# A vision tower on one core: the PSUM slot ring, the work on the side engines, and the order of PE inside a scan step

## The chip, the core and the metric

The kernel runs on one core of a Trainium2 chip. The core has five engines that run at the same time and wait for each other by semaphores: TensorE (PE, matrix products into PSUM), VectorE (DVE), ScalarE (ACT), GpSimd (POOL) and SyncE (SP, which here only starts transfers). The metric is the time of one launch on the device, in microseconds (us); lower is better.

## The reference

`h = layernorm(h + part(h))` is applied four times behind a first map `h = tok(x)`, to 2048 tokens (32 sequences of 64) of 64 features. The change touches only `tok` and the first part, a two-way selective scan (Mamba):

```python
# tok: 2048 x 64 points, 32 Gaussian components, plus an obstacle term
lp = -0.5 * |x - mean_c|^2 / g^2 - 2 * log(g) - log(2 pi)
V  = 1500 * obstacle(x) + logsumexp(lp, over 32 components) - log(32)
# scan: 128 channels, 16 states n
x, z = split(h @ W_in.T);  x = silu(x)
dt_r, Bm, Cm = split(x @ W_xproj.T);  dt = softplus(dt_r @ W_dt.T + b_dt)
h_n[l] = exp(dt[l] * A_n) * h_n[l-1] + (dt * x)[l] * Bm[l, n]     # forward; the same backward
y[l]   = sum_n h_n[l] * Cm[l, n] + D * x[l]
y = concat(y_f * silu(z), y_b * silu(z));  y = y * sigmoid(...mean of y...);  out = y @ W_out.T
```

A feed-forward part with 16 routed experts, an attention and a mixture of experts follow. Their code is the same before and after.

## The kernel before

**Memory.** `arena` is one large tensor in SBUF of which most others (`exps`, `logmax`, `u`, `delta`, `du`, `dA`, `planes`, `table`) are views. PSUM (`ps`) has eight banks, used in pairs: four slots in the first stage; in the scan banks 0 to 3 are two slots and banks 4 to 7 hold the two sums y, forward and backward.

**Stage 1, 32 blocks of likelihoods.** For block k PE writes log densities into a slot (`likelihoods`, L771, two products of 512 columns), DVE takes the maximum (L1187), ACT copies it as a rounded high part (`split_max`, L477), DVE makes the low part (L1193), PE subtracts both (`take_max`, L782, four products), ACT takes the exponential (L483), POOL adds its two halves (`fold_exps`, L364) and DVE sums (`total`, L1183). `ORDER` says which slot a unit has: its place in the list modulo 4. `free(unit)` makes PE wait until the unit four places earlier in the list has been consumed. Three units are no blocks and stand in the list too: `"V"` (transposes of V, the result of `tok`, first half of the tokens), `"x"` (its projection), `"dbl"` and `"dt"` (the projections that give B, C and dt). PE's program is written by block number: take_max(k), then perhaps such a unit, then likelihoods(k + 3). So the list has places that the program does not walk one by one: behind "V" the product of block k + 3 is issued right behind take_max(k), but waits for the exponential of this same block k.

Beside this, ACT and DVE work on the obstacle term in eight pieces for each quarter of the tokens (`obstacle_part`), POOL spreads the selection matrix `sel` (four casts, L405), adds a shared matrix to the experts' `table` (eight pieces, `add_shared`, L376), and sums parts of the obstacle term. SP waits for all eight pieces of `table` before it starts 64 transfers of routed weights (`wsel`, L331), which the feed-forward part needs.

**Stage 2, 32 scan steps.** Step k is half k // 16 of the tokens, state k % 16. PE spreads row n of B (`next_B`, L835) over a slot; DVE multiplies by `du` (L1267), in place, and runs two scans over the slot (L1276, `scanned0` forward and `scanned1` backward) with decays that ACT makes (L651) once the scan before has released `dA`. PE spreads row n of C (`next_C`) over the other slot, which needs both scans of the step before; ACT copies it (L658); POOL multiplies the states by it (L421, one for each direction, `hC_ready0`, `hC_ready1`); PE adds the result to y with an identity (`accumulate`, L850; at steps 0 and 16 also the D term, L846). In one step PE's program is: C(k), an extra product for the second half of the tokens (`second_half`: "V", x, z, B/C, dt), sum 0 of step k - 1, B(k + 1), sum 1 of step k - 1. The extra product goes into the slot that C(k) has just left, so it waits for ACT's copy, and B(k + 1) waits until ACT has copied the extra result out (`taken`). ACT finds these extras in its own `second_half` (L555 to L600): x and z are copied first and get their silu some steps later.

**Stage 3**, everything behind y, about 264 us.

## Time and profile before

| | us |
|---|---|
| median of three runs | 581.25 |
| lowest, highest | 579.87, 585.4 |
| the profiled execution: its own time | 587.89 |
| the profiled execution: first to last instruction (span) | 586.1 |

```profile
PE 448.3 (76%) x1786; PEld 219.8 (38%) x1786; DVE 408.3 (70%) x494; ACT 273.1 (47%) x361; POOL 237.2 (40%) x136
PE   3987778568968878888778579998786379999920
DVE  5699956786868999999999554114437734555565
PEclk9899997859979988999999855559555559999975
```

The first line is the busy time of each engine and its share of the span. The other three cut the span into 40 slices of 14.65 us; a digit is the busy share in tenths, and in the last line the clock granted to PE (9: full, 2.4 GHz; 5: half, 1.2 GHz). Stage 1 is slices 1 to 8, the scan 9 to 22, stage 3 the rest. No engine is busy all the time, so what is worth something has to be read stage by stage.

### The profile page before, as it was taken

To read this page: it belongs to the slowest core of one execution; us is meant where nothing else is said; L and a number is where in the kernel's file an instruction comes from. 1 tells how busy PE (TensorE), PEld (TensorE's weight loads), DVE (VectorE), ACT (ScalarE), POOL (GpSimd) and SP (SyncE) were. 2 spreads that over 40 slices of the span, in tenths; PEclk is the share of its full clock that TensorE was granted. 3 is DMA by queue.
4 is the path that set the end of the run, shared out by engine and by line. 5 is a ranking of instruction groups with operands and counts; after the bars stand their busy time and mean duration, and the time that the engine had idled before them with its cause. 6 is when DMAs were issued, how large, how long until landed. Compare 5 with 4: busy or idle time off the path is not lost.

```text
span 586.1 us, 5681 instructions
## 1 busy us (share of the span) xinstructions
PE 448.3 (76%) x1786; PEld 219.8 (38%) x1786; DVE 408.3 (70%) x494; ACT 273.1 (47%) x361; POOL 237.2 (40%) x136
## 2 busy tenths in 40 slices
PE   3987778568968878888778579998786379999920
PEld 1433333223323323333223276687565332222220
DVE  5699956786868999999999554114437734555565
ACT  2556574863758857355555013103322135556421
POOL 2486964593757899588888501000020000000000
PEclk9899997859979988999999855559555559999975
DMA  5831000222222220000000300000000000000001
GB/s 173 318 71 46 0 2 27 63 64 70 64 64 70 63 66 25 0 1 0 1 1 1 72 0 1 1 1 1 0 1 0 1 1 0 1 1 1 0 0 36
DMA packets 26674, 19.16 MB, mean 33 GB/s; under 512 B 6503, under 2 KB 24344, under 8 KB 26264
## 3 DMA queue, kind: packets, MB, share of 16 engines
q1 hardware_dynamic: 26360, 18.31, 10.5%
q10 hardware_dynamic: 288, 0.52, 0.2%
q8 instruction: 14, 0.23, 0.2%
q14 instruction: 12, 0.10, 0.1%
HBM read 9.39 MB, written 0.52 MB: 17 GB/s over the span
## 4 chain that ended last, share of the span: by engine, by line
PE 43%; DVE 31%; ACT 12%; issue 7%; POOL 5%; DMA 1%; SPq 0%; DVEq 0%; POOLq 0%; ACTq 0%
DVE arena L1276 6%; PE ps L1082 6%; PE ps L1064 5%; DVE scanbufs L1276 5%; ACT arena L651 4%; DVE ps L1267 4%; PE ps L850 4%; POOL arena L364 2%; PE ps L960 2%; PE ps L942 2%; DVE arena L1187 2%; PE ps L964 2%; PE ps L771 2%; PE ps L1071 2%; ACT scanbufs L658 2%
## 5 line engine op out<-in xcount | busy, mean ns | idle before, releaser
L651 ACT ACTIVATE arena<-arena,Aneg 128x1008 f32<-128x1008 f32 x64 | 71.4, 1133 | 51.7 <-DVE arena L1276 28.5
L421 POOL TENSOR_TENSOR arena<-scanbufs 128x1024 f32<-128x1024 f32 x32 | 76.8, 2422 | 22.0 <-ACT scanbufs L658 9.7
L1276 DVE TENSOR_TENSOR_SCAN scanbufs<-arena,ps 128x1024 f32<-128x1024 f32 x32 | 71.4, 2274 | 1.7 <-issue 1.2
L1276 DVE TENSOR_TENSOR_SCAN arena<-arena,ps 128x1024 f32<-128x1024 f32 x32 | 71.4, 2274 | 0.8 <-DVE ps L1267 0.2
L1415 DVE TENSOR_TENSOR arena<-arena,ps 128x512 f32<-128x512 f32 x64 | 41.1, 684 | 38.3 <-PE ps L1071 38.3
L835 PE MATMUL ps<-arena,sel 96*128 96x512 bf16 x128 | 40.7, 402 | 32.2 <-DVE scanbufs L1276 12.3
L850 PE MATMUL ps<-arena,ident 128*128 128x512 f32 x128 | 63.6, 620 | 2.2 <-POOL arena L421 2.2
L364 POOL TENSOR_TENSOR arena<-arena 128x512 f32<-128x512 f32 x32 | 41.6, 1303 | 40.8 <-ACT arena L483 40.7
L740 ACT ACTIVATE arena<-ps,b 128x512 f32<-128x512 f32 x64 | 40.5, 684 | 36.8 <-PE ps L1064 36.8
L771 PE MATMUL ps<-arena,scanbufs 64*128 64x512 f32 x128 | 39.6, 705 | 17.4 <-DMA scanbufs<-centered 9.3
L1267 DVE TENSOR_TENSOR ps<-ps,arena 128x1024 f32<-128x1024 f32 x32 | 38.9, 1215 | 15.0 <-PE ps L835 15.0
L421 POOL TENSOR_TENSOR h<-scanbufs,arena 128x1024 f32<-128x1024 f32 x16 | 37.7, 2358 | 26.4 <-issue 14.9
L782 PE MATMUL ps<-max_parts,minus_ident 128*128 128x512 f32 x128 | 39.7, 436 | 9.8 <-DVE max_parts L1193 9.8
L483 ACT ACTIVATE arena<-ps 128x1024 f32<-128x1024 f32 x32 | 32.5, 1016 | 19.0 <-PE ps L782 18.6
L1187 DVE TENSOR_REDUCE arena<-ps 128x32 f32<-128x1024 f32 x32 | 38.8, 1213 | 3.1 <-PE ps L771 3.1
L835 PEld LDWEIGHTS ps<-arena,sel 96*128 96x128 bf16 x128 | 11.1, 100 | 76.1 <-issue 60.9
L658 ACT ACTIVATE scanbufs<-ps 128x1024 f32<-128x1024 f32 x32 | 32.3, 1010 | 13.6 <-PE ps L835 13.5
L421 POOL TENSOR_TENSOR centered<-scanbufs,arena 128x1024 f32<-128x1024 f32 x16 | 37.8, 2361 | 0.0
L782 PEld LDWEIGHTS ps<-max_parts,minus_ident 128*128 128x128 f32 x128 | 23.4, 204 | 37.4 <-DVE max_parts L1193 29.7
L1064 PE MATMUL ps<-xs,w 64*128 64x512 f32 x128 | 35.7, 636 | 2.0 <-DVE arena L1408 2.0
L1082 PE MATMUL ps<-arena,w 128*64 128x512 f32 x128 | 34.9, 618 | 0.0
L850 PEld LDWEIGHTS ps<-arena,ident 128*128 128x128 f32 x128 | 24.2, 195 | 27.8 <-issue 19.4
(212 smaller groups left out, 699.4 us busy)
## 6 DMA issues: line engine op xcount, KB each, us to landing
wsel<-arena SPq DMA_DIRECT2D x64, 128.0 KB, 2.2
arena<-in_WrT SPq DMA_DIRECT2D x1, 2048.0 KB, 9.5
scanbufs<-in_points SPq DMA_DIRECT2D x6, 256.0 KB, 4.7
w<-in_w SPq DMA_DIRECT2D x3, 512.0 KB, 4.9
arena<-in_compact SPq DMA_DIRECT2D x4, 256.0 KB, 4.2
arena<-in_x SPq DMA_DIRECT2D x1, 1024.0 KB, 4.9
scanbufs<-in_points ACTq DMA_DIRECT2D x2, 256.0 KB, 3.7
scanbufs<-centered SPq DMA_DIRECT2D x16, 32.0 KB, 1.9
```

Of the source, the lines that this page charges most:

```text
L364: pool.tensor_tensor(folded[k % 3], exps[k % 3][:, :, 0:C // 2], exps[k % 3][:, :, C // 2:C], ALU.add)\
L421: pool.tensor_tensor(hC[d][k % 2], Ccopy[k % 2], hs[d][k % 2], ALU.mult)\
L651: act.activation(dA[d].rearrange("p (b l) -> p b l", l=L)[:, :, lo:lo + L - 1], dl[:, :, lo:lo + L - 1], ACT.Exp, scale=Aneg[:, d, n:n + 1 ...
L771: mm = pe.matmul(slot(k)[:, b * BANK:(b + 1) * BANK], features[u][r, tile * P:(tile + 1) * P], blockdiag[r, u].rearrange("p t c -> p (t c) ...
L782: mm = pe.matmul(slot(k)[:, b * BANK:(b + 1) * BANK], minus_ident[:], part[k % 2][:, 16 * b:16 * b + 16].unsqueeze(2).broadcast_to([P, 16, ...
L835: mm = pe.matmul(slot[:, q * BANK:(q + 1) * BANK], sel[:, row, :], planes[:, half * HALF + q * BANK:half * HALF + (q + 1) * BANK], start=T ...
L850: mm = pe.matmul(ps[:, 4 + 2 * d + q, :], ident[:], hC[d][k % 2][:, q * BANK:(q + 1) * BANK], start=False, stop=False, skip_group_check=True)
L1064: pe.matmul(ps[:, n % 4, :], w1[r, n % E, :], xs[r, n // E * BANK:(n // E + 1) * BANK], start=True, stop=True).then_inc(sem("z_done"), 1)
L1082: pe.matmul(ps[D * (e % 2):D * (e % 2) + D, 6 + c % 2, :], w2[:, e, :], hg[:, n % 4, :], start=False, stop=(e >= E - 2), skip_group_check= ...
L1187: dve.tensor_reduce(block_rows(logmax, k), slot(k).rearrange("p (t c) -> p t c", c=C), AX_X, ALU.max)\
L1267: event(dve.tensor_tensor(dBu_slot(k), dBu_slot(k), du[:, HALF_TOKENS[k // NS]], ALU.mult), "dBu_ready", k + 1)
L1276: dve.tensor_tensor_scan(o, a, x, 0.0, ALU.mult, ALU.add).then_inc(sem(f"scanned{d}"), 1)
```

## The change

Its parts:

1. `ORDER` gets "dbl" and "dt" at its end, without a hole, and PE walks it unit by unit: the consumer of the unit at place i, then `issue` of the unit at place i + 3. ACT and DVE take "dbl" and "dt" at blocks 31 and 32 instead of 28 to 31.
2. The obstacle term is done every seven blocks instead of eight and so ends inside the loop.
3. `sel` is spread by ACT, eight casts of 512 columns at the odd blocks 9 to 23, instead of four casts of 1024 on POOL.
4. POOL adds three pieces of `table` inside the loop (blocks 13, 16, 19), two behind it and three in scan steps 2, 4 and 6, instead of eight at odd blocks 11 to 25.
5. In a scan step PE's order becomes C(k), sum 0, extra product, sum 1, B(k + 1).
6. The extras for the second half of the tokens: silu of x and z straight out of PSUM, the table load ahead of the wait; B/C and dt in quarters, one for each of the steps 3, 4, 5 and 6; z at steps 8 and 12; the rest of the chain moves up by one to three steps.

```diff
-        ORDER = list(range(24)) + ["V"] + [24, 25, "x"] + [26, 27, 28, "dbl"] + [29, 30, 31, None, "dt"]
+        ORDER = list(range(24)) + ["V", 24, 25, "x"] + list(range(26, BLOCKS)) + ["dbl", "dt"]
...
-            for k in range(BLOCKS):
-                take_max(k)
...
-                if k + 3 < BLOCKS:
-                    likelihoods(k + 3)
...
+            for unit, later in itertools.zip_longest(ORDER, ORDER[3:]):
+                if unit in range(BLOCKS):
+                    take_max(unit)
+                if later is not None:
+                    issue(later)
...
-                if 11 <= k < 27 and k % 2:
...
-                    add_shared(k // 2 - 5)
-                if k in (6, 8, 28, 30):
...
-                    pool.tensor_copy(sel[:, rows_], sel32[:, rows_].unsqueeze(2).broadcast_to([96, 8, P]))\
...
+                if k in (13, 16, 19):
+                    add_shared((13, 16, 19).index(k))
+            add_shared(3)
+            add_shared(4)
...
+                if k in (2, 4, 6):
+                    add_shared(k // 2 + 4)
-                if k == 11:
+                if k == 10:
...
-                if k == 13:
+                if k == 12:
...
                 if k == 2:
-                    act.wait_ge(sem("x_projected"), 2)
-                    act.activation(half_of(u, 1), dBu_slot(k + 1), ACT.Copy).then_inc(sem("kept"), 1)
...
+                    silu(at, half_of(u, 1), "u_ready", "x_projected", 2)
+                if k in (3, 4):
+                    q = slice((k - 3) * BANK, (k - 2) * BANK)
+                    act.wait_ge(sem("dbl_done"), k - 1)
+                    act.activation(rest[1][0:96, q], at[0:96, 0:BANK], ACT.Copy).then_inc(sem("kept"), 1)
...
+                if 9 <= k < 25 and k % 2:
...
+                    act.activation(sel[:, rows_], sel32[:, rows_].unsqueeze(2).broadcast_to([96, 4, P]), ACT.Copy)\
...
-            taken = {1: ("VT_ready", 2), 2: ("kept", 1), 3: ("kept", 2), 4: ("kept", 3), 6: ("kept", 4),
-                     7: ("kept", 5)}
+            taken = {1: ("VT_ready", 2), 2: ("u_ready", 2), 3: ("kept", 1), 4: ("kept", 2), 5: ("kept", 3), 6: ("kept", 4),
+                     8: ("z1_ready", 1), 12: ("z0_ready", 1)}
...
             for k in range(1, 2 * NS):
                 next_C(k)
+                accumulate(0, k - 1)
                 second_half(k)
-                accumulate(0, k - 1)
+                accumulate(1, k - 1)
                 if k + 1 < 2 * NS:
                     next_B(k + 1)
-                accumulate(1, k - 1)
...
+                if k == 5:
+                    plane_rest(1, 1, rest[1])
                 if k == 8:
-                    plane_rest(1, 1, rest[1])
-                if k == 12:
```

Three places of the changed order follow. Line numbers of after are some lines off those of before: L771, L782, L807 become L778, L789, L814; L835, L846, L850, L791, L799 become L829, L840, L844, L798, L806.

PE before, end of stage 1, from the product of block 27 on (scanbufs: a block's product; minus_ident: its take_max, of blocks 25 to 30; WxT: "dbl"; WdT: "dt"):

```order
L771 MATMUL ps<-arena,scanbufs 128x512 x2
L782 MATMUL ps<-max_parts,minus_ident 128x512 x4
L771 MATMUL ps<-arena,scanbufs 128x512 x2
L782 MATMUL ps<-max_parts,minus_ident 128x512 x4
L807 MATMUL ps<-arena,WxT 96x512 x2
L771 MATMUL ps<-arena,scanbufs 128x512 x2
L782 MATMUL ps<-max_parts,minus_ident 128x512 x4
L771 MATMUL ps<-arena,scanbufs 128x512 x2
L782 MATMUL ps<-max_parts,minus_ident 128x512 x4
L771 MATMUL ps<-arena,scanbufs 128x512 x2
L782 MATMUL ps<-max_parts,minus_ident 128x512 x8
L807 MATMUL ps<-arena,WdT 128x512 x2
```

PE after, the same place, from the products of blocks 27 and 28 on (take_max of blocks 26 to 31):

```order
L778 MATMUL ps<-arena,scanbufs 128x512 x4
L789 MATMUL ps<-max_parts,minus_ident 128x512 x4
L778 MATMUL ps<-arena,scanbufs 128x512 x2
L789 MATMUL ps<-max_parts,minus_ident 128x512 x4
L778 MATMUL ps<-arena,scanbufs 128x512 x2
L789 MATMUL ps<-max_parts,minus_ident 128x512 x4
L778 MATMUL ps<-arena,scanbufs 128x512 x2
L789 MATMUL ps<-max_parts,minus_ident 128x512 x4
L814 MATMUL ps<-arena,WxT 96x512 x2
L789 MATMUL ps<-max_parts,minus_ident 128x512 x4
L814 MATMUL ps<-arena,WdT 128x512 x2
L789 MATMUL ps<-max_parts,minus_ident 128x512 x4
```

Before, the product of block 28 stands between take_max 25 and 26; now one take_max lies between an exponential and the product that waits for it, and both projections are issued behind the last block's product.

PE before, the scan from B(0) to the extra product of step 2 (sel: B or C; ident,arena 64x128: the transposes of V; diagD and ident: a sum; WinT: x):

```order
L835 MATMUL ps<-arena,sel 128x512 x8
L791 MATMUL ps<-ident,arena 64x128 x8
L846 MATMUL ps<-arena,diagD 128x512 x2
L850 MATMUL ps<-arena,ident 128x512 x2
L835 MATMUL ps<-arena,sel 128x512 x2
L846 MATMUL ps<-arena,diagD 128x512 x2
L850 MATMUL ps<-arena,ident 128x512 x2
L835 MATMUL ps<-arena,sel 128x512 x2
L799 MATMUL ps<-squares,WinT 128x512 x2
```

PE after, the same place:

```order
L829 MATMUL ps<-arena,sel 128x512 x8
L840 MATMUL ps<-arena,diagD 128x512 x2
L844 MATMUL ps<-arena,ident 128x512 x2
L798 MATMUL ps<-ident,arena 64x128 x8
L840 MATMUL ps<-arena,diagD 128x512 x2
L844 MATMUL ps<-arena,ident 128x512 x2
L829 MATMUL ps<-arena,sel 128x512 x4
L844 MATMUL ps<-h,ident 128x512 x2
L806 MATMUL ps<-squares,WinT 128x512 x2
```

B(2) stood behind the first sum and now stands behind both; C(2) follows it at once, and a sum stands between C and the extra product.

ACT before, end of stage 1 (L477: split_max, L483: exponential, L632: dt, L530 and L534: softplus, L542: a plane of B/C, L505, L509: obstacle, L514: logarithm of the sums):

```order
L542 ACTIVATE arena<-centered 64x1024
L477 ACTIVATE max_parts<-arena 128x32
L483 ACTIVATE arena<-ps 128x1024
L505 ACTIVATE arena<-arena 128x512
L632 ACTIVATE arena<-ps,bdt 128x1024
L483 ACTIVATE arena<-ps 128x1024
L530 ACTIVATE arena<-arena 128x1024
L534 ACTIVATE arena<-arena 128x1024
L542 ACTIVATE arena<-centered 32x1024
L509 ACTIVATE arena<-arena 128x512
```

ACT after, the same place, from split_max of block 31 on (L474, L480, L597, L527, L531, L539, L511 are the same work):

```order
L474 ACTIVATE max_parts<-arena 128x32
L539 ACTIVATE arena<-ps 96x1024
L480 ACTIVATE arena<-ps 128x1024
L539 ACTIVATE arena<-centered 64x1024
L597 ACTIVATE arena<-ps,bdt 128x1024
L480 ACTIVATE arena<-ps 128x1024
L527 ACTIVATE arena<-arena 128x1024
L531 ACTIVATE arena<-arena 128x1024
L539 ACTIVATE arena<-centered 32x1024
L511 ACTIVATE arena<-arena 128x512
```

Two planes that lay ahead of block 31 now lie behind its split_max; the obstacle work is gone from here.

## Rows read from the trace of the kernel before

**Rows 1.** Windows by stage: us; PE, PEld, DVE, ACT, POOL busy; clock; DMA
```profile
27.00:72.15 45.15, 36.12 (x136) 16.03 (x134) 43.61 (x58) 28.42 (x54) 35.25 (x30) 1.00 0.16 41
72.15:110.58 38.43, 29.79 (x100) 14.71 (x101) 24.31 (x36) 22.62 (x37) 19.42 (x16) 0.87 0.09 25
...
118.29:229.55 111.26, 88.01 (x224) 35.28 (x224) 94.33 (x50) 74.11 (x72) 82.82 (x37) 0.88 0.22 63
229.55:322.00 92.45, 76.87 (x199) 30.22 (x198) 91.76 (x51) 50.04 (x47) 72.96 (x32) 0.98 0.00 1
```

**Rows 2.** Timeline of DVE: start, us; products 0, 1, 2, 6, 7, 16, 31
```profile
118.29 1.23 DVE L1267 TENSOR_TENSOR ps<-ps,arena 128x1024 f32<-128x1024 f32 x1
...
123.94 1.21 DVE L1267 TENSOR_TENSOR ps<-ps,arena 128x1024 f32<-128x1024 f32 x1
...
133.89 1.23 DVE L1267 TENSOR_TENSOR ps<-ps,arena 128x1024 f32<-128x1024 f32 x1 [4.24 <-PE ps L835]
...
161.48 1.21 DVE L1267 TENSOR_TENSOR ps<-ps,arena 128x1024 f32<-128x1024 f32 x1
...
172.68 1.23 DVE L1267 TENSOR_TENSOR ps<-ps,arena 128x1024 f32<-128x1024 f32 x1 [4.31 <-PE ps L835]
...
229.55 1.23 DVE L1267 TENSOR_TENSOR ps<-ps,arena 128x1024 f32<-128x1024 f32 x1
...
318.95 1.21 DVE L1267 TENSOR_TENSOR ps<-ps,arena 128x1024 f32<-128x1024 f32 x1
```

**Rows 3.** Timeline of PE, blocks 21 to 31 [idle before <-releaser]
```profile
72.15 1.91 PE L782 MATMUL ps<-max_parts,minus_ident 128*128 128x512 f32 x4 [1.93 <-DVE max_parts L1193]
73.99 2.40 PE L791 MATMUL ps<-ident,arena 128*64 128x128 f32 x16
...
101.46 1.13 PE L771 MATMUL ps<-arena,scanbufs 64*128 64x512 f32 x4 [1.11 <-ACT arena L483]
...
104.77 1.13 PE L771 MATMUL ps<-arena,scanbufs 64*128 64x512 f32 x4 [1.11 <-ACT arena L483]
...
110.58 0.70 PE L782 MATMUL ps<-max_parts,minus_ident 128*128 128x512 f32 x2 [0.53 <-DVE max_parts L1193]
```

**Rows 4.** Timeline of ACT, dt of the first half, one of its last passes
```profile
111.63 1.10 ACT L632 ACTIVATE arena<-ps,bdt 128x1024 f32<-128x1024 f32 x1
```

**Rows 5.** DVE beside POOL: L1193 in a window, L1215 (ns min/median/max), L1200
```profile
27.00:72.00 45.00, 9.32 (x17) 1.00 0.16 41
...
L1215 DVE TENSOR_SCALAR diagD<-ident,Dcol x2: 273/1302/2331, 40.1 to 44.2; 128x128 f32<-128x128 f32 x2
...
209.64 2.80 DVE L1200 TENSOR_TENSOR arena<-arena 32x1024 f32<-32x1024 f32 x1
```

**Rows 6.** Groups by line with forms apart, POOL's additions to the weight table
```profile
L376 POOL TENSOR_TENSOR arena<-arena,WsT 128x512 f32<-128x512 f32 x8 | 10.6, 1325 | 0.0
```

**Rows 7.** Timelines of PE, POOL, ACT in step 12, whose product starts at 204.02
```profile
204.25 0.59 PE L835 MATMUL ps<-arena,sel 96*128 96x512 bf16 x2 [1.09 <-DVE arena L1276]
204.68 1.88 PE L850 MATMUL ps<-h,ident 128*128 128x512 f32 x4
...
204.37 2.37 POOL L421 TENSOR_TENSOR centered<-scanbufs,arena 128x1024 f32<-128x1024 f32 x1
...
205.18 1.00 ACT L658 ACTIVATE scanbufs<-ps 128x1024 f32<-128x1024 f32 x1
```

**Rows 8.** Timeline of PE in scan step 1
```profile
124.17 1.01 PE L835 MATMUL ps<-arena,sel 96*128 96x512 bf16 x2 [2.47 <-DVE scanbufs L1276]
126.29 2.88 PE L791 MATMUL ps<-ident,arena 128*64 128x128 f32 x16 [1.11 <-ACT scanbufs L658]
```

**Rows 9.** Timeline of ACT, a table load of scan step 5
```profile
159.02 1.28 ACT L547 ACT_TABLE_LOAD   x1
```

**Rows 10.** Timelines of SP's queue and of PE, weight loads and their first reader
```profile
96.13 126.85 SPq L331 DMA_DIRECT2D wsel<-arena  x64
...
341.84 13.89 PE L942 MATMUL ps<-WoutT,arena 128*128 128x64 f32 x64 [3.06 <-DVE arena L1291]
```

146 lines of the change are left out of this document (65 added, 81 removed).

## The prediction

> **What bounds the kernel.** I cut the span into stages first and looked for the engine that is nearly always busy [rows 1]. Up to block 21 that is DVE: 43.61 of 45.15 us. From 72.15 to 110.58 nobody is (PE 29.79, DVE 24.31, ACT 22.62 of 38.43): a chain of short waits. In scan steps 0 to 15 DVE has 94.33 of 111.26 us, in the later steps 91.76 of 92.45. So the late steps show the floor: from product 16 to product 31, 318.95 - 229.55 = 89.4 us, lie 15 steps and four passes of 1.23 in which DVE takes the first half of y, which leaves 84.4/15 = 5.63 us a step; step 0 took 5.65 (118.29 to 123.94) [rows 2]. Sixteen steps at 5.625 are 90.0; steps 0 to 15 took 229.55 - 118.29 = 111.26 [rows 2]. Excess 21.3 us, of which about 2.8 is work that DVE has to do anyway (two remainders of planes, `plane_rest`). The late blocks show their wait directly: the product of a block starts 3.31 us behind the last one (101.46 and 104.77) and waits 1.11 us for ACT's exponential [rows 3], where a maximum, a sum and a low part are some 1.9 us of DVE. Stage 3 is not touched.
>
> All times below are on the profiled execution, 587.89 us (span 586.1); the median of the runs, 581.25, is 0.989 of it.
>
> **Part 1, the ring.** I walked PE, ACT and DVE through units 21 to "dt" in the new order, with durations from the trace: product 1.06, take_max 1.06, exponential 1.0 started 1.17 behind its take_max, maximum 1.14, split and low part 0.5, transposes of V 2.3 (2.40 less the overlap [rows 3]), "dbl" and "dt" 1.72 each, silu with its two table loads 3.6. take_max 21 stays at 72.15, the transposes start at 74.0 [rows 3]. take_max 22 is now ahead of product 24, so take_max 24 comes at 82.05 (before 84.94). The silu of x still holds ACT from 81.8 to 85.4: take_max 25 at 85.9, 26 at 89.7, 27 at 91.8, 28 at 94.0, 29 at 96.1, "dbl" 97.2, 30 at 98.95, "dt" 100.0, take_max 31 at 101.75. Before it was 110.58 [rows 3]: 8.8 us earlier. Behind it ACT has the second plane, dt, the exponential, and two passes of softplus, five of 1.0 to 1.1 us [rows 4], then DVE two products of the size of those of the scan [rows 2], 1.25 each with the step between them: the scan opens at 109.3, 7.5 us behind take_max 31; before 118.29 - 110.58 = 7.7. The tail is as long as before, although two planes moved into it, because take_max 31 now finds split_max done and ACT runs without a gap. **-9.0 us**. Lower bound, with one more wait of 1.1 us in each of seven blocks: -1.3; upper, with none left at all: -12.
>
> **Parts 2, 3, 4 in stage 1.** DVE loses time to POOL. L1193 needs 0.17 to 0.19 us alone and took 9.32 for 17, an excess of 6.3; L1215 took 2.33 against 0.27, while POOL ran a cast and a fold back to back [rows 5]. With single rows of that kind about 11 us were lost from 27 to 72. POOL was busy 35.25 us there [rows 1], and 6.0 of it leaves (three additions of 1.3 [rows 6], two casts of 1.03). In proportion -1.9; the casts and additions were also what made folds late, so I take **-2.5**, between 0 and -6. ACT's eight casts are some 0.6 each (half of a 1.0 pass over 1024 columns); ACT is busy 28.42 of 45.15 [rows 1] and most of it hides: **+0.5**, at worst +3.
> Behind the loop two additions of 1.3 run on POOL just where DVE makes delta and du, with two SBUF inputs. Nearest row: L1200 of 1.2 us took 2.80 beside POOL [rows 5]. **+1.3**, between 0 and +2.6.
> The Trainium skill, "SBUF — State Buffer", "SBUF: two separate sides", states that DVE with two SBUF inputs and POOL exclude each other for a whole instruction. By it the sum would take the full +2.6 there, and nothing in the scans, which read one input from PSUM.
>
> **Parts 5 and 6, step by step.** T is the start of a step's product; an undisturbed step has C at T+0.23, sum 0 from T+0.66 to T+2.37 (four pieces 0.43 apart), ACT's copy of C until T+2.2, POOL's second product until T+2.72 [rows 7]. With the new order sum 1 then ends at T+4.4, B(k+1) at T+4.9, the next product could start at T+5.1: 0.5 us to spare. A quarter projection (0.86) fits: T+5.6. A half one (1.06) makes 0.2 late.
> Step 1: C at half speed, then D term and sum 0, 8 pieces, the first three at 0.86, since PE ran at half speed from 124.17 to about 127.4 (C 1.01 against 0.59, transposes 2.88 against 2.40) [rows 3, 7, 8]; transposes 2.3, D term and sum 1 3.44, B 0.45: product 2 at T+12.15 instead of 9.95 (123.94 to 133.89) [rows 2]: **+2.2**. In exchange C(2) follows at once: step 2 is 5.65, was 8.46 (-2.8). Step 3 waits for a late copy of C behind silu (ACT's exponentials until T+2.2, copy T+3.3, then quarter, sum 1, B): 6.5, was 6.74 (-0.2). Step 4 -1.1. Step 5 +1.4: its remainder of a plane moves here. Step 6: 5.63, was 11.2 (172.68 - 161.48 [rows 2]; the copy of C waited for a silu between two table loads of 1.28 [rows 9], and a whole B/C product followed at half clock): -5.6. Step 7 -1.8, step 8 +0.5, steps 9 to 11 as before. Steps 12 to 14: POOL's extra 2.37 holds hC, and B now stands behind the sums that want it: -1.6 + 0.3, since the remainder of step 12 is gone. Step 15 -0.3. Sum **-9.0**. Lower bound: the +2.2 and 1.1 us in each of the three steps that wait, nothing from step 6: -2; upper: all excess but the planes, -18.
> **Half clock.** PE fell to half speed in some places of the scan for about 3.5 us. A sum is 1.7 then 3.4, and B behind both sums has 0.5 to spare, not 2.2. One or two dips more on the path: **+1.0**, between 0 and +4.
> **SP.** `table` is complete after scan step 6, about 161; 64 transfers of 126.85/64 = 1.98 us end at 288, their reader starts at 341.84 [rows 10], some 323 after: **0**. The cover is 35 us.
>
> **Sum.** -9.0 - 2.5 + 0.5 + 1.3 - 9.0 + 1.0 = -17.7. 587.89 - 17.7 = 570.2; times 0.989: **563.7 us**.
>
> **Rivals.**
> A, only one of the two big terms comes (the late blocks stay one exponential per block because ACT's own order, with silu at block 24, holds them; or the scan's excess only moves, because B waits for POOL behind both sums): -8.7, (587.89 - 8.7) x 0.989 = 572.8. For it: ACT stands in every link of both. Against: the scan's worst step has a named cause that is gone. 0.18.
> B, no change: the ring walk and the scan both only shift waits. PE, ACT and DVE would each have to find a new wait of 17 us where they are 60 to 85% busy. 581, 0.05.
> C, slower: B behind both sums at half clock. C, two sums and B are 8.6 us then, with hand-overs 9.0 against 5.625: +3.4 a step. Six such steps more than today eat the gain, ten give 563.7 + 34 = 598. For it: the clock was 0.88 in steps 0 to 15 [rows 1]. Against: 0.98 later, at the same load, and dips ended by themselves. 0.05.
> D, all hidden costs nothing and every excess goes, the ring's -12 and the scan's -13 or more: -25, 556.7. 0.10. The forecast itself: 0.62, 558 to 569.
>
> **Numbers.** Range: the forecast, most of A and of D: 556 to 574. A measurement of this kernel tells about 1% from no change, 575.4 to 587.1. Faster: forecast, D, A but its edge: 0.87; same: B and the edge of A: 0.08; slower 0.05.
>
> **What would show it.** Right: take_max 31 near 100 and the first product of the scan near 107; L1193's 17 rows at 6 to 7 us; step 1 over 11 us, step 6 and 7 at 5.6; step 12 over 6.5; DVE over 90% busy from step 2 on. Wrong: late blocks still 3.3 us apart; POOL's additions in steps 2, 4 and 6 pushing B; steps after 17 above 5.7, which would be the half clock on the path.

## The result

The changed kernel takes 555.84 us (median of four executions, 549.07 to 562.7), the kernel before beside it 582.66. The forecast was 563.7 us with a range of 556 to 574. The executions of the kernel after stand in two groups: with those of its second measurement, five of ten are at 549 to 552 us and five at 561 to 565, and none is near the median that lies between them. The ratio of the two medians is 0.954, that of the quick group alone to the kernel before 0.943 [0.935, 0.952]; ratios below, too, are of the quicker executions where there are two groups. No execution of the kernel before was under 579.8 (78 of them in all). The profiled execution of after is one of the quick group: 550.22 us, span 548.4.

Windows of after by the same stages as [rows 1] (us; PE, PEld, DVE, ACT, POOL busy; clock; DMA), then the rest of the span, each kernel's from its product 31 on:

```profile
27.00:65.76 38.76, 34.12 (x127) 15.14 (x127) 37.93 (x56) 30.23 (x58) 30.12 (x25) 1.00 0.18 48
65.76:93.80 28.04, 25.97 (x100) 13.06 (x101) 22.99 (x34) 23.00 (x38) 16.66 (x14) 0.94 0.00 1
103.10:204.45 101.35, 84.02 (x226) 32.50 (x226) 92.83 (x50) 70.28 (x70) 84.47 (x38) 0.95 0.11 32
204.45:297.70 93.25, 78.07 (x195) 29.76 (x196) 91.84 (x52) 49.92 (x47) 72.91 (x32) 0.98 0.20 57
...
294.65:347.48 52.83, 40.90 (x198) 30.04 (x198) 26.25 (x35) 9.91 (x15) 13.53 (x8) 0.65 0.09 20
347.48:379.34 31.86, 27.35 (x320) 20.43 (x320) 13.86 (x25) 9.04 (x17) 0.00 (x0) 0.93 0.01 2
379.34:548.40 169.06, 119.13 (x564) 57.52 (x564) 94.12 (x204) 63.13 (x97) 3.01 (x2) 0.74 0.02 4
```

The same stretches of stage 3 in the kernel before:

```profile
318.95:371.90 52.95, 41.01 (x198) 30.15 (x198) 26.27 (x35) 9.91 (x15) 13.53 (x8) 0.62 0.09 20
371.90:414.60 42.70, 38.19 (x320) 28.25 (x320) 13.86 (x25) 9.47 (x17) 0.00 (x0) 0.66 0.00 1
414.60:586.10 171.50, 121.77 (x564) 58.05 (x564) 94.18 (x204) 63.11 (x97) 3.01 (x2) 0.73 0.02 4
```

Timeline of DVE in after, products 0, 1, 2, 16, 31, for [rows 2]:

```profile
103.10 1.23 DVE L1260 TENSOR_TENSOR ps<-ps,arena 128x1024 f32<-128x1024 f32 x1
...
108.75 1.21 DVE L1260 TENSOR_TENSOR ps<-ps,arena 128x1024 f32<-128x1024 f32 x1
...
120.32 1.23 DVE L1260 TENSOR_TENSOR ps<-ps,arena 128x1024 f32<-128x1024 f32 x1 [5.86 <-PE ps L829]
...
204.45 1.21 DVE L1260 TENSOR_TENSOR ps<-ps,arena 128x1024 f32<-128x1024 f32 x1
...
294.65 1.21 DVE L1260 TENSOR_TENSOR ps<-ps,arena 128x1024 f32<-128x1024 f32 x1
```

Timeline of PE in after, for [rows 3]: take_max 21, the transposes, then take_max 29, "dbl", 30, "dt" and 31:

```profile
65.76 1.13 PE L789 MATMUL ps<-max_parts,minus_ident 128*128 128x512 f32 x4 [2.02 <-DVE max_parts L1187]
66.82 1.58 PE L798 MATMUL ps<-ident,arena 128*64 128x128 f32 x16
...
88.94 1.13 PE L789 MATMUL ps<-max_parts,minus_ident 128*128 128x512 f32 x4
89.91 1.88 PE L814 MATMUL ps<-arena,WxT 128*96 128x512 f32 x4
91.22 1.43 PE L789 MATMUL ps<-max_parts,minus_ident 128*128 128x512 f32 x4
92.49 1.88 PE L814 MATMUL ps<-arena,WdT 128*128 128x512 f32 x4
93.80 1.43 PE L789 MATMUL ps<-max_parts,minus_ident 128*128 128x512 f32 x4
```

What they show: take_max 31 starts at 93.80 (before 110.58), product 0 at 103.10 (118.29), product 16 at 204.45 (229.55), product 31 at 294.65 (318.95); take_maxes are 2.6 us apart or less at the end of stage 1 where they were 3.31. Stage 3 is 548.4 - 294.65 = 253.75 us where it was 267.15. Its first part, up to a pause of TensorE, is 52.8 and 53.0 us, and what differs lies behind that pause: the stretch up to DVE's next copy of h holds 320 matmuls in both and is 31.9 us at a clock of 0.93 instead of 42.7 at 0.66, and 2.4 us more come later.

One execution isn't the kernel, though. The experiments below gave more traces of the same stages. Eight traces of kernels whose stage 1 is that of before up to block 21 have take_max 21 at 68.6 to 72.2, 69.8 in the mean, and eleven traces with POOL's new work have it at 65.1 to 69.1, 66.1 in the mean. From take_max 21 to 31 the nine with the old ring take 36.6 us in the mean (34.6 to 38.9), the eleven with the new one 27.7 (27.0 to 28.6). So 3.7 of the 6.4 us up to block 21, and 8.9 of the 10.4 in the ring, belong to the change; the trace of before was a slow one of its kind there.

| part | forecast, us | the two traces | over all traces |
|---|---|---|---|
| up to block 21 (POOL, ACT's casts) | -2.0 | -6.4 | -3.7 |
| ring, block 21 to 31 | -9.0 | -10.4 | -8.9 |
| behind take_max 31 | +1.3 | +1.6 | +1.6 |
| scan steps 0 to 15 | -9.0 | -9.9 | -9.9 |
| scan steps 16 to 30 | +1.0 (half clock) | +0.8 | +0.8 |
| stage 3 | 0 | -13.4 | 0 to -13.4, by execution |
| sum | -17.7 | -37.7 | -20.1, or -33.5 |

(587.89 - 20.1) x 0.989 = 561.5 us is the upper group of the kernel after. Both traces of this kernel are of quick executions; that the 12 us of the upper group lie in stage 3 is worked out from the sum, not read from a trace of it.

### The profile page after: what moved, and what is told of

Same layout as the page of the kernel before. It is cut to its first block, busy times and chain, and to the rows that moved or that the text cites. A ratio compares the mean times of both kernels' runs of the same rounds, so it can differ in the third digit from the quotient of the medians.

```text
span 548.4 us, 5686 instructions
## 1 busy us (share of the span) xinstructions
PE 426.7 (78%) x1786; PEld 206.0 (38%) x1786; DVE 403.1 (73%) x494; ACT 273.6 (50%) x368; POOL 234.2 (43%) x132
## 4 chain that ended last, share of the span: by engine, by line
PE 41%; DVE 32%; issue 15%; ACT 7%; POOL 4%; DMA 1%; SPq 0%; DVEq 0%; POOLq 0%; ACTq 0%
PE ps L1076 6%; DVE ps L1260 5%; PE ps L1058 5%; DVE arena L1269 5%; DVE scanbufs L1269 4%; PE ps L844 4%; DVE arena L1181 3%; PE ps L936 3%; PE ps L778 2%; PE ps L954 2%; PE ps L1065 2%; PE ps L958 2%; PE ps L789 2%; PE ps L929 2%; POOL arena L365 1%
## 5 line engine op out<-in xcount | busy, mean ns | idle before, releaser
L844 PE MATMUL ps<-arena,ident 128*128 128x512 f32 x128 | 61.0, 601 | 3.2 <-POOL arena L416 3.2
L829 PE MATMUL ps<-arena,sel 96*128 96x512 bf16 x128 | 38.8, 393 | 30.9 <-DVE scanbufs L1269 12.0
L778 PE MATMUL ps<-arena,scanbufs 64*128 64x512 f32 x128 | 38.3, 688 | 10.6 <-DMA scanbufs<-centered 9.3
L416 POOL TENSOR_TENSOR h<-scanbufs,arena 128x1024 f32<-128x1024 f32 x16 | 37.7, 2357 | 16.7 <-issue 9.7
L789 PE MATMUL ps<-max_parts,minus_ident 128*128 128x512 f32 x128 | 37.4, 415 | 6.3 <-DVE max_parts L1187 6.3
L1058 PE MATMUL ps<-xs,w 64*128 64x512 f32 x128 | 34.3, 616 | 2.0 <-DVE arena L1401 2.0
L844 PEld LDWEIGHTS ps<-arena,ident 128*128 128x128 f32 x128 | 23.4, 189 | 33.3 <-issue 18.5
L480 ACT ACTIVATE arena<-ps 128x1024 f32<-128x1024 f32 x32 | 32.4, 1013 | 5.6 <-PE ps L789 5.2
L829 PEld LDWEIGHTS ps<-arena,sel 96*128 96x128 bf16 x128 | 10.8, 98 | 63.5 <-issue 59.5
L844 PE MATMUL ps<-centered,ident 128*128 128x512 f32 x64 | 31.8, 620 | 2.9 <-POOL centered L416 2.9
L789 PEld LDWEIGHTS ps<-max_parts,minus_ident 128*128 128x128 f32 x128 | 22.0, 190 | 31.4 <-DVE max_parts L1187 24.5
```

Source lines behind the costliest of these rows:

```text
L416: pool.tensor_tensor(hC[d][k % 2], Ccopy[k % 2], hs[d][k % 2], ALU.mult)\
L778: mm = pe.matmul(slot(k)[:, b * BANK:(b + 1) * BANK], features[u][r, tile * P:(tile + 1) * P], blockdiag[r, u].rearrange("p t c -> p (t c) ...
L789: mm = pe.matmul(slot(k)[:, b * BANK:(b + 1) * BANK], minus_ident[:], part[k % 2][:, 16 * b:16 * b + 16].unsqueeze(2).broadcast_to([P, 16, ...
L829: mm = pe.matmul(slot[:, q * BANK:(q + 1) * BANK], sel[:, row, :], planes[:, half * HALF + q * BANK:half * HALF + (q + 1) * BANK], start=T ...
L844: mm = pe.matmul(ps[:, 4 + 2 * d + q, :], ident[:], hC[d][k % 2][:, q * BANK:(q + 1) * BANK], start=False, stop=False, skip_group_check=True)
L1058: pe.matmul(ps[:, n % 4, :], w1[r, n % E, :], xs[r, n // E * BANK:(n // E + 1) * BANK], start=True, stop=True).then_inc(sem("z_done"), 1)
```

## The experiments

Each ran beside the kernel before, whose medians were 582.4 to 585.6 us.

**The kernel once more, and its three parts alone.** ring_only has parts 1 and 2, scan_only 5 and 6, side_only 3 and 4. Their cores:

```diff
 ring_only
+            for unit, later in itertools.zip_longest(ORDER, ORDER[3:]):
...
 scan_only
                 next_C(k)
+                accumulate(0, k - 1)
                 second_half(k)
-                accumulate(0, k - 1)
+                accumulate(1, k - 1)
                 if k + 1 < 2 * NS:
                     next_B(k + 1)
-                accumulate(1, k - 1)
...
 side_only
-                    pool.tensor_copy(sel[:, rows_], sel32[:, rows_].unsqueeze(2).broadcast_to([96, 8, P]))\
+                    act.activation(sel[:, rows_], sel32[:, rows_].unsqueeze(2).broadcast_to([96, 4, P]), ACT.Copy)\
...
-                if 11 <= k < 27 and k % 2:
+                if k in (13, 16, 19):
+                    add_shared((13, 16, 19).index(k))
```

after_again: 

> The changed kernel itself, to see how its times fall. Stage 3 (from product 31 of the scan to the end) took 253.75 us in the profiled execution against 267.15 before, with the same instructions; the clock granted in the routed layers was 1.0 against 0.54. Theory L (the level of the clock there is a matter of the single execution): the times of this kernel lie in two groups some 12 us apart, near 550 and 562, and some runs of the kernel before also show a quicker stage 3. Theory D (the change brings the higher clock about, for instance because the 64 weight transfers now run until about 285 instead of 223): the kernel before never shows it and this kernel nearly always does.

ring_only: 

> Only the walk of the slot ring unit by unit, with the places of dbl and dt and the obstacle term every seven blocks; casts and table additions stay on POOL as before, the scan is the old one. My walk through the blocks gave -9.0 us up to the first product of the scan (118.29 before). If it is the ring that made take_max 21 to 31 shorter (38.43 to 28.04 us after), take_max 31 minus take_max 21 is 28 to 30 us here and the first product comes at 107 to 110. Rival (the side work on POOL had held up these blocks): it stays above 34 us. Steps 0 to 15 of the scan stay at 111 us. Median 571 to 575, lower by 12 where stage 3 gets the higher clock.

scan_only: 

> Only the new order of PE in a scan step and the new extras of the second half; stage 1 as before. Theory: product 0 at 118.3 as before, product 16 minus product 0 at 101 to 102 us (before 111.26, after 101.35), step 1 longer than 9.95 (11 to 12.2), step 6 at 5.6 plus nothing. Rival A of the prediction (the gain in the scan needs the earlier parts, or only moves): 108 or more. Median 571 to 574, lower by 12 where stage 3 gets the higher clock. The 64 weight transfers keep their old place here (96 to 223), so theory D, which ties the clock of stage 3 to them, expects stage 3 at 267, theory L either.

side_only: 

> Only the selection cast on ACT and the moved table additions; ring, obstacle term and scan order as before. Theory (POOL's casts and additions held DVE up in blocks 6 to 21): take_max 21 comes 4 to 5 us earlier than 72.15, L1193's rows between 27 us and there sum to about 6.5 instead of 8.3 to 9.3, the two table additions behind the loop cost 1 to 1.5 us where DVE makes delta and du; sum -3 to -4. Rival (the term is only the proportional -1.9, ACT's casts cost 0.5 and the additions 1.3): no change within 1 us. The weight transfers are late here as in the changed kernel: theory D expects a stage 3 near 254 in the profiled execution, theory L either.

Measured: after_again 548.86 to 552.37 and 561.58 to 564.57, three executions each, ratio of the quicker ones 0.943 [0.940, 0.947]. ring_only 572.55, ratio 0.982 [0.979, 0.985]; take_max 21 to 31 took 28.6 us, products 0 to 16 took 107.82, stage 3 263.2. scan_only 573.91 (560.45 to 576.93); products 0 to 16 took 100.95 us, 16 to 31 90.2. side_only 576.2 (570.72 to 584.68), ratio 0.984 [0.979, 0.989]; take_max 21 at 66.75, take_max 21 to 31 in 38.92, behind take_max 31 9.0 us, stage 3 267.17.

What follows: each part does in its own stage most of what it does in the changed kernel, but the parts don't simply add. ring_only was expected to leave products 0 to 16 at 111 us and took 3.6 less. Most of that is step 6 (8.48 us where the kernel before has 11.20), whose product for B/C ran at full clock there. PE in step 6, before and ring_only:

```profile
165.81 3.73 PE L807 MATMUL ps<-arena,WxT 128*96 128x512 f32 x4 [3.51 <-ACT scanbufs L658]
```
```profile
155.90 1.96 PE L819 MATMUL ps<-arena,WxT 128*96 128x512 f32 x4 [3.51 <-ACT scanbufs L656]
```

side_only, with the old ring, gave back behind block 21 what it had gained before it: its product 0 came at 114.64 us, where the eight traces with stage 1 as before have it at 112.4 to 118.3. In its trace POOL's new work alone is thus worth nothing by product 0; in the changed kernel its gain up to block 21 stays, behind the new ring.

The quicker stage 3 is a matter of its own. scan_only's trace, of the 560.45 us execution, has stage 3 at 253.81 with the weight transfers in their old place, and side_only's, of a 584.28 us execution, has them late and stage 3 at 267.17. So the moved weight transfers are neither needed for it nor enough. Nor does it belong to the scan alone, as far as the times tell: side_only's executions at 570.72 to 573.83 us, at a mean clock of 0.840 to 0.854 where the traced one had 0.820, leave 254 to 257 us for stage 3 if product 31 came as in the trace (315.33 us). No trace of them was kept.

**The order within a scan step.** after_old_order is after with PE's old order in a step; hoist_d_b_first is after with the D terms of y started between C(0) and B(1), and B ahead of sum 1 in the steps without an extra product.

```diff
 hoist_d_b_first
+            for d in range(2):
+                start_y(d, 0)
...
                 second_half(k)
-                accumulate(1, k - 1)
+                if k in taken:
+                    accumulate(1, k - 1)
                 if k + 1 < 2 * NS:
                     next_B(k + 1)
+                if k not in taken:
+                    accumulate(1, k - 1)
```

after_old_order: 

> The changed kernel with PE's old order in a scan step (C, extra product, sum 0, B, sum 1), everything else as changed: silu out of PSUM, quarters of B/C and dt, their new steps. Theory O (the order itself makes the gain of steps 2 to 7): step 1 back at 10 us, step 2 at 8.4, steps 3 to 5 at 6.7, products 0 to 16 take 107 to 111 us instead of 101.4. Theory E (the extras make it: silu without its own copy pass, half as long pieces): 103 to 105, since step 1 is shorter by 1.6 and the quarters save at steps 6 and 7. Steps 17 and later: 5.62 each, step 18 too, which takes 6.43 with the new order. The median follows: between +2 and +9 us on the changed kernel of the same level of the clock in stage 3.

hoist_d_b_first: 

> The changed kernel with two edits: the D terms of the first half (eight pieces) stand between C(0) and B(1), where PE waits for ACT's copy, and B(k+1) goes ahead of sum 1 in the steps that have no extra product. If step 1 is long (11.6 us) because D terms and both sums stand ahead of B(2), it falls by 3.4 to 5 us, to 6.5 to 8; step 13 (5.65) stays, step 18 falls from 6.43 to 5.62. Products 0 to 31: 191.5 minus 4 to 6. Rival (the half clock of PE in step 1 is what costs, and stays): step 1 at 9.5 or more.

Measured: after_old_order 561.98, ratio 0.964 [0.956, 0.972]; products 0 to 16 in 102.98 us (after 101.35), step 1 10.55, step 2 8.46, step 12 5.73, step 18 5.62, stage 3 263.5. hoist_d_b_first 557.57 (555.7 to 559.67), ratio 0.953 [0.948, 0.959]; products 0 to 16 in 97.89, step 1 6.44, step 12 8.87, step 18 5.62, stage 3 264.93. Timelines of PE, step 1 and step 12 of hoist_d_b_first:

```profile
102.08 5.42 PE L837 MATMUL ps<-arena,diagD 128*128 128x512 f32 x8
107.33 0.60 PE L829 MATMUL ps<-arena,sel 96*128 96x512 bf16 x2
...
177.13 3.54 PE L846 MATMUL ps<-h,ident 128*128 128x512 f32 x4 [0.97 <-POOL h L416]
```

What follows: of the scan's 9.9 us the order within a step is worth 1.6, and 0.8 of it is given back in step 18. The rest doesn't need it. Part 6 takes 4.8 us from what ring_only has left (107.82 to 102.98); of the 3.6 us that ring_only takes from 111.4, most lies in step 6, which part 6 shortens too, so that scan_only comes to 100.95 without the ring. The D terms fit into step 0 (8 pieces, 5.42 us at 102.08, between C(0) and B(1)) and take 5 us out of step 1. In step 12 a sum of 1.88 us took 3.54 at 177.13, at half clock behind two pauses of PE, and put the product 3.2 us late.

**A wide product more, against the clock.** The first theory of the clock was that PE does too little in stage 3's feed-forward part. Both kernels got one projection of 512 columns a second time there, at the pause of PE.

```diff
+                if hf:
+                    pe.matmul(ps[:, 2, :], WiT[:], hT[:, 0:BANK], start=True, stop=True)
```

after_wide: 

> The changed kernel with one more product of 512 columns (its result is overwritten) in the feed-forward part, while PE waits for DVE's copy of the second half of hT. In the profiled executions the clock rose about there after (four products of 512 columns at L946 took 1.98 us), and stayed at half before (3.78). Theory W (a longer run of wide products there decides the level): nearly all runs fall in the lower group, near 550, and none near 562. Theory P (it is chance, or the phase of the execution): two groups as before, some 12 us apart, about half each. The product itself costs 0 to 0.6 us.

before_wide: 

> The kernel before with the same one product more. It has shown 17 times between 579.9 and 587.9 and never the quicker stage 3. Theory W: about 12 us less, near 571. Theory P: 580 to 586 again, or two groups.

Measured: after_wide 554.6 (549.43 to 561.83), ratio 0.944 [0.938, 0.951]; before_wide 580.99 (573.07 to 584.65), ratio 0.986 [0.979, 0.994]. The spread is as wide as without it: the theory isn't borne out. One execution of before_wide at 573.07 us (mean clock 0.852, the traced one 0.825) is quicker than any of the kernel before; it has no trace.

**The start of stage 3 alone.** Here DVE repeats its last sum over y (1.24 us) at the end of the scan, two or four times. Nothing ahead of it changes, and stage 3 has the same instructions.

```diff
             take_y(1)
+            for _ in range(4):
+                link(dve.tensor_reduce(ymean[:, 1, HB:2 * HB], yz[1][:, HALF:TOK].rearrange("p (b l) -> p b l", l=L),
+                                       AX_X, ALU.add))
```

before_shift2: 

> The kernel before; at the end of the scan DVE repeats its last sum over y twice (1.24 us each), ahead of the point that stage 3 waits for. Everything up to product 31 stays, and everything of stage 3 too, only 2.5 us later. By the work alone 583.8 + 2.5 = 586.3 (the median of the kernel before beside the first experiments is 583.8). Theory P (whether stage 3 gets the quicker level, 253.8 us, or the slower one, 267.2, depends on when it begins against what TensorE did before): some or all executions are 10 to 13 us shorter than that, 573 to 577. Theory L (the level is given by chance to an execution, whatever the instants): the kernel before showed it in none of 28 executions, so all stay at 582 to 590.

before_shift4: 

> As the last one with four repeats: stage 3 begins 5 us later. By the work alone 588.8. Theory P: a share of quicker executions, 575 to 579, that differs from the share at 2.5 us. Theory L: all at 585 to 593.

after_shift2: 

> The kernel after with the same two repeats: stage 3 begins 2.5 us later. The kernel after had 5 of 10 executions at 549 to 552 and 5 at 561 to 565. Theory P: the share of the quicker ones changes, all at 551 to 555 or all at 563 to 568. Theory L: half of them again at 551 to 555.

before_shift4_again: 

> The kernel before with four repeats of the last sum over y, as before_shift4, which gave 572.9 to 573.9 us in 4 of 7 executions and 583.6 to 590.0 in the others, but whose trace is of one of the others. Theory P (the start of stage 3 decides the pattern of the clock): again a good share at 573 to 574, and the trace of such a one has the same instants up to product 31 (313.5 us), a rise of the clock at TensorE's pause in the feed-forward part that stays up for some 27 us, and stage 3 at about 257.6 us, the 5 us of the repeats with it. Theory L (chance alone): the share is near that of the kernel before, none in 80.

Measured: before_shift2 581.91 (578.78 to 583.12, twelve executions), ratio 0.996 [0.993, 0.998]. before_shift4 at 572.87 to 573.85 in four of seven executions, the others 583.56 to 589.96; before_shift4_again at 572.9 to 574.53 in four of six: ratios of the quicker ones 0.982 [0.979, 0.985] and 0.981 [0.976, 0.985]. after_shift2 560.03, five of six at 559.73 to 561.04, one at 554.33; ratio 0.958 [0.954, 0.962]. Four added passes, 5 us of DVE's time, made the kernel before 10 us quicker in eight of thirteen executions, where without them none of 78 was. With two, one execution of six of the kernel after was quick, where without them five of ten were; so few can't tell that from chance.

Windows of the pause of TensorE in stage 3 (1.4 us from 0.1 us ahead of DVE's copy of h) and of the 26 us behind it, in before, before_shift4_again, before_shift2, after and before_shift4, in this order:

```profile
371.90:373.30 1.40, 0.03 (x1) 0.03 (x1) 1.30 (x2) 0.00 (x0) 0.00 (x0) 0.50 0.00 0
...
373.30:399.30 26.00, 26.00 (x228) 19.93 (x228) 3.88 (x6) 4.85 (x8) 0.00 (x0) 0.55 0.01 1
```
```profile
370.17:371.57 1.40, 0.02 (x1) 0.02 (x1) 1.30 (x2) 0.00 (x0) 0.00 (x0) 0.83 0.00 0
...
371.57:397.57 26.00, 23.55 (x316) 19.24 (x316) 10.18 (x19) 7.52 (x14) 0.00 (x0) 1.00 0.01 2
```
```profile
367.53:368.93 1.40, 0.03 (x1) 0.03 (x1) 1.30 (x2) 0.00 (x0) 0.00 (x0) 1.00 0.00 0
...
368.93:394.93 26.00, 26.00 (x240) 20.98 (x240) 4.58 (x7) 4.85 (x8) 0.00 (x0) 0.61 0.01 1
```
```profile
347.48:348.88 1.40, 0.02 (x1) 0.03 (x1) 1.29 (x2) 0.00 (x0) 0.00 (x0) 0.83 0.00 0
...
348.88:374.88 26.00, 23.55 (x316) 19.24 (x316) 10.18 (x19) 7.52 (x14) 0.00 (x0) 1.00 0.01 2
```
```profile
370.36:371.76 1.40, 0.03 (x1) 0.04 (x1) 1.30 (x2) 0.00 (x0) 0.00 (x0) 0.50 0.00 0
371.76:397.76 26.00, 26.00 (x228) 19.83 (x228) 3.87 (x6) 4.80 (x8) 0.00 (x0) 0.56 0.00 1
```

There are three patterns. In before the clock is 0.50 all through the pause and rises some 25 us later. In before_shift2 it is 1.00 from the pause's first moment (it rose a little ahead of it) and falls again behind the next product. In before_shift4_again and after it rises within the pause (0.83 over it), stays up for all of the 26 us behind it, and 316 matmuls fit where there were 228 or 240. The repeats of 2.5 us moved this pause by only 1.2 us against product 31 and those of 5 us by 3.9 (DVE's copy came 53.05 us behind product 31 in before, 54.27 and 56.97 in these). With that taken off, stage 3 takes 265 to 267.4 us in the first pattern, 261 to 263.5 in the second, and 253.8 or 253.9 in the third, with the same instructions (after_short below, 255.20, is also of the third, with one DVE copy cut in two).

The last two windows are of the same kernel as before_shift4_again, in an execution of 586.2 us: the first pattern. In it the clock had fallen 13.12 us behind product 31, in the one of 572.9 us 12.97, with DVE's copy at 56.98 and 56.97. Over all twenty traces the pattern goes with the place of the rise against that copy. In the five traces of the third pattern the clock rose 0.34 to 0.45 us behind the copy's start; in six of the second between 0.5 us ahead of it and its very start; in seven there was no rise there. In best_pause1, with two copies there, it rose 0.27 us ahead of the first and fell again, and in after_wide, with one product more in the pause, 0.64 us behind the copy's start (its stage 3 is the 261.0; the six have 263.2 to 263.5). This is a relation that the traces show, not yet a cause.

**The pause itself.** One, or three, more of DVE's copy of h make the pause longer; a copy in two pieces, with PE starting behind the first, makes it shorter (0.84 us of idle instead of 1.38).

```diff
+            for _ in range(1):
+                link(dve.tensor_copy(hT[:, HALF:TOK], banks(6, 8, D)))
             dve.tensor_copy(hT[:, HALF:TOK], banks(6, 8, D)).then_inc(sem("hT_b"), 1)
...
 after_short
+            for q in range(2):
+                dve.tensor_copy(hT[:, HALF + q * BANK:HALF + (q + 1) * BANK], banks(6 + q, 7 + q, D)).then_inc(sem("hT_b"), 1)
```

before_pause1: 

> The kernel before; DVE copies the transposed second half of h (1.22 us, ahead of the feed-forward layers) twice instead of once, so that the pause of TensorE some 53 us behind product 31 is 2.6 us instead of 1.38. Nothing else changes; by the work alone 583.6 + 1.25 = 584.9. Theory R (the clock of stage 3 is decided at that pause: after 30 us without a gap at half clock it rises there, stays up, falls again 3.5 us later or does not rise at all, and a longer pause changes which): in many executions the clock rises at the pause and the time is 4 to 13 us shorter, 572 to 581. Theory E (only what TensorE did long before, and the instant at which stage 3 begins, matter): 582 to 590 in all executions.

before_pause3: 

> As the last one with four copies instead of one: a pause of about 5.1 us. By the work alone 587.4. Theory R: the clock rises at the pause in all executions, or, if a pause itself lets it fall again, in none; either way nearly all executions agree. 575 to 584 if it rises. Theory E: 585 to 592.

after_short: 

> The kernel after with the pause shortened: the copy of h is made in two pieces of 512 columns, and TensorE starts the first projection of the feed-forward layer behind the first piece, a pause of about 0.8 us instead of 1.38. By the work alone 0.6 us faster. The kernel after had 5 of 10 executions at 549 to 552 us and 5 at 561 to 565. Theory R: the quicker group grows or vanishes: all at 548 to 551.5, or all at 559 to 564. Theory E: half of the executions in each group again, 0.6 us lower.

Measured: before_pause1 585.2 (582.75 to 588.44), ratio 1.003 [0.999, 1.007]; before_pause3 588.76, ratio 1.008 [1.005, 1.012]; both traces show no rise at the pause. after_short at 551.6 to 552.12 in four of six executions, 561.92 and 564.07 in the others, ratio 0.944 [0.938, 0.949]. A longer pause brought no quick group in 24 executions, and a shorter one neither made it certain nor took it away: the length of the pause alone doesn't decide, and what is left is when the pause comes.

**The fastest order, and the pattern on purpose.** best has hoist_d_b_first's D terms, and in step 12 the extra product ahead of sum 0 and B ahead of sum 1. best_pause1 adds the longer pause, best_late three and a half repeats of the last sum over y.

```diff
+                if k == 12:
+                    second_half(k)
...
+                late = k in taken and k != 12
+                if late:
+                    accumulate(1, k - 1)
```

best: 

> The kernel after, with the two matmuls that start y for each plane put ahead of the step's B for steps 0 and 1 together (sum 0 and 1 of step 1 then follow C at once), the extra half product of step 12 ahead of sum 0, and B of the next step ahead of sum 1 in step 12 and in the steps without an extra half product. Expected: step 1 at 6.4 us (after 11.57), step 12 at 5.7 (after 7.21), step 18 at 5.65 (after 6.43), the others as in the kernel after: product 0 to product 31 in 191.5 - 5.1 - 1.5 - 0.8 = 184.1 us. With stage 3 at 253.8 us the span is 548.4 - 7.4 = 541.0 and the time 542.8; at 265 it is 554. If a half clock takes back what the order gives, as in step 12 of the kernel with the early start of y (8.86), product 0 to 31 stays at 187 and the time is 3 us more.

best_pause1: 

> The fastest kernel so far (553.3 us, in which the clock rose at that pause for 3.5 us and fell again; stage 3 263.5 us) with the copy of h made twice: pause 2.6 us. By the work alone 554.5. Theory R: the share of executions with stage 3 at 253.8 us goes up, these at 544 to 546. Theory E: 554 to 559.

best_late: 

> The fastest order of instructions (553.3 us) with three and a half repeats of the last sum over y (1.24 us each), which by the two kernels with such repeats moves TensorE's pause in stage 3 by some 3.0 us (in the kernel after two repeats moved it by 1.3, in the kernel before four by 3.9). In the trace of the fastest order the clock rose 0.2 us ahead of that pause and fell again; in the kernel after it rose 0.4 behind the start of the pause and stayed. Theory P: the pause now stands to the clock's instants as in the kernel after, and in at least half of the executions the time is 553.3 + 3.0 - 9.7 = 546 to 548 us. Theory L, or no such relation: 556 to 558.

Measured: best 553.26 (552.52 to 558.04), ratio 0.950 [0.947, 0.954]; step 1 6.44, step 12 7.38, step 18 5.62, products 0 to 31 in 185.79 us, stage 3 263.45. best_pause1 558.61, ratio 0.954 [0.949, 0.958]; step 12 5.73, products 0 to 31 in 184.15 us. best_late 556.59 (554.98 to 558.31), ratio 0.951 [0.948, 0.956]. Step 12 of best, timeline of PE, and the pause of best_late, windows as above:

```profile
175.81 1.67 PE L806 MATMUL ps<-squares,WinT 64*128 64x512 f32 x4 [1.40 <-ACT scanbufs L651]
177.41 3.09 PE L846 MATMUL ps<-h,ident 128*128 128x512 f32 x4
```
```profile
343.74:345.14 1.40, 0.02 (x1) 0.03 (x1) 1.30 (x2) 0.00 (x0) 0.00 (x0) 1.00 0.00 0
...
345.14:371.14 26.00, 26.00 (x239) 21.11 (x240) 4.58 (x7) 4.96 (x8) 0.00 (x0) 0.61 0.00 1
```

Step 12 keeps 1.8 us: the sum behind the extra product ran partly at half clock (3.09 us instead of 1.88), and so did the extra product (1.67 instead of 1.13). Its wait of 1.40 us for ACT's copy of C costs next to nothing: best_pause1's trace has the same order and the same wait at full clock, and its step 12 took 5.73. best_late aimed at moving the pause by 3.0 us against the scan's end and moved it by 3.3 (343.84 - 287.53 = 56.31, against 340.30 - 287.25 = 53.05 in best). The clock was up 0.16 us ahead of the copy, and the pattern was again the middle one, as the rows would have it. The expected 546 to 548 didn't come; a move of 2.8 us wasn't tried. This order has the shortest scan, and none of best's six executions is of the third pattern by its time; its median is 0.7% under that of the ten executions of the kernel after (556.9), less than what separates the latter's two groups.

## Why the prediction was off

**The range missed by one term: "Stage 3 is not touched", taken as 0 us.** The instructions weren't touched, but their time was: -13.4 us in the profiled execution and, by the times, about as much in half of the others. The other terms together came to -20.1 where -17.7 had been forecast, which gives 561.5 us. The upper group (561 to 565) lies inside the range and near the forecast of 563.7; the quick group lies under it, and the median between the two only just under it. The profile of before had shown stage 3 at half clock for long stretches while PE was 95% busy; the prediction looked for half clock in the scan and nowhere else. It should have carried stage 3 as a term whose size hangs on when it starts, with the gain of a full clock as its lower bound. Moving the start alone gave the kernel before the quick level in eight of thirteen executions, with the same instructions in stage 3; that is shown. That a moved start can also take it away, as in after_shift2, is only suggested. What sets the instants at which the clock may change isn't shown: in all eight traces with the old scan and the old ring the clock fell 12.8 to 13.1 us behind product 31, so these instants go along with the program to within some tenths of a us, and which pattern an execution gets goes with such tenths (12.97 us where the kernel with four repeats took 572.9, 13.12 where it took 586.2). The Trainium skill, "TensorE: Matmul & The Clock Gate", section "Part 1: The HAM clock gate (the "warmup" mystery)", says that the monitor's window is free-running and does not reset when a kernel starts. The rows agree that the rise doesn't follow the pause (it came from 0.5 us ahead of DVE's copy to 0.4 behind). But if it ran free against the program, the kernel before would be expected to have its share of quick executions, and it had none in 78.

**The ring: right, in place and size.** -9.0 forecast (8.8 up to take_max 31, 0.2 behind it), -8.9 over all traces. take_max 31 was forecast at 101.75 and came at 93.80, but relative to take_max 21 at 29.6 us, measured 28.0. The named steps hold: the last take_maxes and products of after stand without a gap, where each block had waited 1.11 us for an exponential [rows 3], and the transposes took 1.58 us at full clock where 2.40 had been taken over.

**POOL: right in kind, too small.** The 16 low parts of L1187 (L1193 before) took 6.34 us (the mark set was 6 to 7; [rows 5] has 9.32 for 17), and the two scalings took 0.27 each where one had taken 2.33. The window of L1187 in after, and its group of L1209 (ns min/median/max):

```profile
27.00:66.00 39.00, 6.34 (x16) 1.00 0.18 48
...
L1209 DVE TENSOR_SCALAR diagD<-ident,Dcol x2: 274/274/274, 37.9 to 39.9; 128x128 f32<-128x128 f32 x2
```

-3.7 instead of -2.0: the proportion of POOL's work that left made it too small, though it lies inside the bounds that were set (0 to -6). That the casts and additions also delayed folds, as the text had it, would account for the rest, and was only argued.

**Behind take_max 31: the size right, the reason only in part.** Timelines of POOL (the second addition) and DVE in after, and of both in ring_only:

```profile
99.73 2.25 POOL L377 TENSOR_TENSOR arena<-arena,WsT 128x512 f32<-128x512 f32 x1
...
99.33 1.53 DVE L1239 TENSOR_TENSOR arena<-arena 128x1024 f32<-128x1024 f32 x1
...
100.89 2.18 DVE L1240 TENSOR_TENSOR arena<-arena 128x1024 f32<-128x1024 f32 x1
```
```profile
106.55 1.33 POOL L410 TENSOR_TENSOR arena<-arena 128x512 f32<-128x512 f32 x1 [1.69 <-ACT arena L514]
...
106.78 2.18 DVE L1245 TENSOR_TENSOR arena<-arena 128x1024 f32<-128x1024 f32 x1
```

delta and du took 1.53 and 2.18 us beside the additions, where before they took 1.23 and 1.22: 1.3 us, the forecast +1.3; the tail grew from 7.7 to 9.3. But ring_only has no addition there and a tail of 9.4: its du took the same 2.18 us beside another operation of POOL (L410), and its delta began 0.8 us later behind take_max 31 (5.96 us against 5.19). So the new ring lengthens the tail by itself, which the prediction had left as long as before (7.5 against 7.7), and with the additions the tail grows no further. As to the exclusion that the prediction names beside its term, the price of +2.6 didn't come, but the rows look like exclusion by turns: POOL's second addition ended 1.12 us behind the end of delta (101.98 and 100.86), du ended 1.09 us behind the end of that addition (103.07), and in ring_only du ended 1.08 us behind the end of L410 (108.96 and 107.88), each as if it had begun to work only then. DVE lost a part of each of POOL's operations, not the whole.

**The scan: right, -9.0 against -9.9.** Step 1 took 11.57 us (forecast 12.15, before 9.95), step 2 5.65, step 3 6.32 (6.5), step 5 7.27 (7.05), steps 6 and 7 5.63 and under (5.63), step 8 7.02 (7.6), step 12 7.20 (6.75). The saving of step 6 came, but 2.7 of its 5.6 us were the half clock of its B/C product, which ring_only lost without any change to the scan. Step 12's wait is where it was put, on POOL:

```profile
182.13 1.98 PE L844 MATMUL ps<-h,ident 128*128 128x512 f32 x4 [0.96 <-POOL h L416]
184.04 1.13 PE L806 MATMUL ps<-squares,WinT 64*128 64x512 f32 x4
185.10 1.99 PE L844 MATMUL ps<-centered,ident 128*128 128x512 f32 x4
186.92 1.03 PE L829 MATMUL ps<-arena,sel 96*128 96x512 bf16 x4
```

The 0.96 us at 182.13 is PE waiting for hC, and three groups of 1.1 to 2 us (sum 0, the extra product, sum 1) stand between it and B. The first four D pieces of step 1 took 3.20 us at half clock; the forecast had three pieces at 0.86 each. Its lower bound for the scan (-2) left out the +1.4, +0.5 and +0.3 of the same sum; with them it is -0.1. Nothing came near it.

**Half clock: right, +0.8 against +1.0.** It is step 18, 6.43 us:

```profile
220.95 0.59 PE L829 MATMUL ps<-arena,sel 96*128 96x512 bf16 x2 [2.06 <-DVE arena L1269]
221.38 3.33 PE L844 MATMUL ps<-h,ident 128*128 128x512 f32 x4
```

Behind an idle 2.06 us the sum took 3.33 us instead of 1.88, and B stands behind it. With B ahead of sum 1 (hoist_d_b_first, best) the step is 5.62.

**The rivals.** A, B and C didn't happen. D's time (556.7) is nearest, but not its reason: the ring gave 8.9, not 12, and the scan 9.9, not 13; step 1, step 5, step 8 and step 12 kept their excess.

## To carry to other kernels

A stage that a change doesn't touch can still change its time: where the profile shows TensorE nearly always busy at half clock, put the gain of a full clock into the range before calling the stage unchanged, and measure a small delay of its start as the control. Take a term's size from several traces of before where it spans a chain of waits; here the one trace of before was 2.4 us above the mean up to block 21 and 1.8 in the ring. Where an order leaves B only 0.5 us, look for the steps in which something ahead of B is late; here they were three (1, 12 and 18), and moving the D terms and B itself mended the first and the last.
